# Attention heads of a graph layer: high halves cast by a transfer, one comparison in two heads moved from VectorE to ScalarE, and a second 0/1 matrix for one source tile

### Which function is being tuned?

```python
x = x + gnn(layernorm(x), adj, ...)          # N = 2048, D = 512, 16 heads of 32
x = x + ffn(layernorm(x)[None], ...)[0]      # shared expert and 16 routed experts, top 2

# gnn:
seq = (x @ W_seq).reshape(N, H, DH)
scores = leaky_relu(score1[:, :, None] + score2[:, None, :], 0.2)
attn = softmax(scores + (1.0 - adj)[None] * MASK_VAL, axis=-1)
hidden = einsum('hij,jhd->ihd', attn, seq).reshape(N, D)
out = elu(hidden @ W_out + b_out)
```

### What was edited?

The high half is made by a casting transfer that GpSimd issues, once TensorE has finished the first sums of the head before and VectorE has written `g32`. `HARD` has 19 tiles in four heads instead of 21. For source tile 7 VectorE also writes `apart`, the xor of `pick` and `mask`: the edges that are not picked. With it the matmuls of tile 7 take 66 columns with `pick` and the 66 negated columns with `apart` in place of `mask`. The operand array `g` is laid out part by part (high, low, negated), no longer tile by tile. One semaphore of the layer norm is replaced by a step counter.

```diff
-HARD = [[2, 5, 7, 10, 12, 14], [2, 5, 8, 11, 14], [2, 5, 8, 11, 14], [2, 5, 8, 11, 14]]
+HARD = [[2, 5, 8, 11, 14], [2, 5, 8, 11, 14], [2, 5, 8, 11, 14], [3, 6, 10, 13]]
+APART = 7
...
+    def gpsimd(pool):
+        for h in range(H):
+            wait_from(pool, first_summed, h - 1)
+            pool.wait_ge(weighted, (h + 1) * 4)
+            pool.dma_start(g[h % 2][:, 0], g32[:]).then_inc(high_ready, 16)
...
-        def high_part(h):
-            act.wait_ge(weighted, (h + 1) * 4)
-            act.activation(g[h % 2][:, :, 0:GW], g32[:], ACT.Copy).then_inc(high_ready, 1)
...
-            dve.wait_ge(high_ready, h + 1)
-            dve.tensor_tensor(g[q][:, :, GW:2 * GW], g32[:], g[q][:, :, 0:GW], ALU.subtract).then_inc(low_ready, 1)
+            dve.wait_ge(high_ready, 16 * (h + 1))
+            dve.tensor_tensor(g[q][:, 1], g32[:], g[q][:, 0], ALU.subtract).then_inc(low_ready, 1)
...
+        def set_apart(h):
+            wait_from(dve, apart_used, h)
+            last = soft_before(h) + SOFT[h % 4].index(APART) + 1
+            dve.wait_ge(over_used, last)
+            dve.tensor_tensor(apart[:].bitcast(I32), pick[APART % RING][:].bitcast(I32), mask_words[:, APART, :],
+                              ALU.bitwise_xor).then_inc(apart_ready, 1)
...
+                if j == APART:
+                    set_apart(h)
...
+            if j == APART:
+                pe.wait_ge(apart_ready, h + 1)
             for t in range(*tiles):
                 r, out = place(h, t)
-                of_pick = pe.matmul(out, pick[j % RING][:, t * P:(t + 1) * P].bitcast(F8),
-                                    operands[:, j, 0:2 * GW],
+                out = out.rearrange("p (s c) -> p s c", s=2)
+                upper = pick[j % RING][:, t * P:(t + 1) * P].bitcast(F8)
+                lower = apart[:, t * P:(t + 1) * P].bitcast(F8) if j == APART else mask[:, j, t * P:(t + 1) * P]
+                cols = DH + 1 if j == APART else GW
+                of_pick = pe.matmul(out[:, :, 0:cols], upper, operands[:, 0:2, j, 0:cols],
                                     start=(j == 0 and r == 0), stop=False, skip_group_check=True)
-                of_mask = pe.matmul(out.rearrange("p (s c) -> p s c", s=2)[:, :, DH + 1:GW],
-                                    mask[:, j, t * P:(t + 1) * P],
-                                    operands[:, j, 2 * GW:3 * GW].rearrange("p (s c) -> p s c", s=2),
+                of_mask = pe.matmul(out[:, :, DH + 1:GW], lower,
+                                    operands[:, 2, j].rearrange("p (s c) -> p s c", s=2),
                                     start=False, stop=(j == T - 1), skip_group_check=True)
...
-            keep["g"] = [asb(f"g{q}", [P, T, G_COLS], F16) for q in range(2)]
+            keep["g"] = [asb(f"g{q}", [P, 3, T, GW], F16) for q in range(2)]
```

More of the change, by code:

```diff
@@ L11 @@
 GW = 2 * (DH + 1)
-G_COLS = 3 * GW
 PER_BANK = 3
@@ L173, in attention_operands @@
     v_made = sem("v_made")
-    moments_ready, rstd_ready = sem("moments_ready"), sem("rstd_ready")
+    moments_ready = sem("moments_ready")
     var_ready = sem("var_ready")
@@ L402, in vector @@
     def vector(dve):
+        rstd_at = []
         def moments(t):
@@ L420, in invert @@
             dve.wait_ge(std_ready, group + 1)
-            dve.reciprocal(rstd[:, lo:hi], std[:, lo:hi]).then_inc(rstd_ready, 1)
+            rstd_at.append(dve_step.did(dve.reciprocal(rstd[:, lo:hi], std[:, lo:hi])))
         def norm(t):
             q = t % 2
-            dve.wait_ge(rstd_ready, t // STATS_GROUP + 1)
+            dve.wait_ge(dve_step.sem, rstd_at[t // STATS_GROUP])
             wait_from(dve, xn_low, t - 1)
@@ L534, in attention_heads @@
     pick = [sb(f"pick{r}", [P, N], U8) for r in range(RING)]
+    apart = sb("apart", [P, N], U8)
     acc_first = [ps(f"acc_first{q}", [P, FIRST // PER_BANK, 512], F32) for q in range(2)]
@@ L541, in attention_heads @@
     g_ready = sem("g_ready")
+    apart_ready, apart_used = sem("apart_ready"), sem("apart_used")
     over_ready = sem("over_ready")
@@ L647, in split_out @@
             act.activation(keep["wr"][0][:], keep["wr_raw"][:], ACT.Copy, scale=WS).then_inc(out_high, 1)
-        high_part(0)
         for h in range(H):
@@ L664, in scalar @@
                     copy_first(h - 1)
-                if n == HIGH_AT and h + 1 < H:
-                    high_part(h + 1)
                 if h == 0 and n < T - FINISH_LATE:
@@ L697, in low_part @@
             q = h % 2
-            dve.wait_ge(high_ready, h + 1)
-            dve.tensor_tensor(g[q][:, :, GW:2 * GW], g32[:], g[q][:, :, 0:GW], ALU.subtract).then_inc(low_ready, 1)
+            dve.wait_ge(high_ready, 16 * (h + 1))
+            dve.tensor_tensor(g[q][:, 1], g32[:], g[q][:, 0], ALU.subtract).then_inc(low_ready, 1)
             dve.wait_ge(low_ready, h + 1)
-            dve.tensor_scalar(g[q][:, :, 2 * GW:3 * GW].rearrange("p t (s c) -> p t s c", s=2),
-                              g[q][:, :, 0:2 * GW].rearrange("p t (s c) -> p t s c", s=2)[:, :, :, DH + 1:GW],
+            dve.tensor_scalar(g[q][:, 2].rearrange("p t (s c) -> p t s c", s=2),
+                              g[q][:, 0:2, :, DH + 1:GW].rearrange("p s t c -> p t s c"),
                               -1.0, None, ALU.mult).then_inc(g_ready, 1)
+        def set_apart(h):
[4 more added lines that the diff above has]
+                              ALU.bitwise_xor).then_inc(apart_ready, 1)
         def fold_later(h):
@@ L899, in tensor @@
             for j in range(LEAD):
-                of_pick, _ = weigh(h, j, laters)
+                of_pick, of_mask = weigh(h, j, laters)
                 of_pick.then_inc(pick_used, 1)
+                if j == APART:
+                    of_mask.then_inc(apart_used, 1)
             if h < H - 1:
@@ L907, in tensor @@
                 finish_laters(h, True)
-    return sync, scalar, vector, tensor
+    return sync, scalar, vector, tensor, gpsimd
 def output_projection(nc, ctx, sem, io, dram, keep):
@@ L1847, in _ @@
             operands[1](pool)
+            heads[4](pool)
             feeding[1](pool)
```

### Where does the old version spend its time?

One profiled execution on the slowest core, in us unless ns is written; L12 is line 12 of the kernel. 1 busy time (PEld: TensorE's weight loads), 2 busy tenths in 40 slices (PEclk: granted clock), 3 DMA queues, 4 the chain that ended last, 5 costly groups with the idle time before them and its releaser, 6 DMA issues.

```text
span 1102.8 us, 33478 instructions
## 1 busy us (share of the span) xinstructions
PE 1043.2 (95%) x14424; PEld 868.0 (79%) x14424; DVE 847.7 (77%) x1455; ACT 689.7 (63%) x728; POOL 120.3 (11%) x179
## 2 busy tenths in 40 slices
PE   4899989999999999997889999999999999999997
PEld 4766989999999999963366778778778777876775
DVE  5649899999999999966878846677667667674564
ACT  3646999999999999935534035556555555553000
POOL 4000000000000000011100012111211211210740
PEclk9999999999999999998989999999999999999999
DMA  9950112231131213138671326777877777777851
GB/s 255 108 143 8 41 40 79 79 79 41 41 79 46 75 41 79 41 68 231 152 229 59 115 78 223 247 242 245 252 228 232 242 235 249 254 241 234 248 171 39
DMA packets 97892, 159.63 MB, mean 145 GB/s; under 512 B 38720, under 2 KB 38720, under 8 KB 95680
## 3 DMA queue, kind: packets, MB, share of 16 engines
q1 hardware_dynamic: 89520, 133.88, 38.7%
q0 software_dynamic: 8224, 23.60, 10.0%
HBM read 140.55 MB, written 21.10 MB: 147 GB/s over the span
## 4 chain that ended last, share of the span: by engine, by line
PE 63%; DVE 17%; ACT 10%; issue 6%; DMA 3%; SPq 1%; DVEq 0%; ACTq 0%
PE p_gate_up L1392 20%; PE p_expert_gate_up L1392 10%; PE p_down L1416 9%; ACT over L657 7%; PE acc_later L864 5%; PE p_expert_down L1392 5%; PE acc_later L867 3%; DVE own L767 3%; DVE pick L787 3%; PE p_b L263 2%; PE p_y L982 2%; PE p_x_turned L1426 2%; DVE pick L792 2%; PE acc_first L864 2%; PE p_w L300 1%
## 5 line engine op out<-in xcount | busy, mean ns | idle before, releaser
L657 ACT ACTIVATE over<-a_row,neg_b 128x2048 int8<-128x2048 f32 x172 | 332.2, 1997 | 0.0
L1392 PE MATMUL p_gate_up<-x_parts,w_shared_parts 128*128 128x256 f16 x2112 | 248.5, 275 | 2.2 <-issue 2.1
L864 PE MATMUL acc_later<-g,pick 128*128 128x132 f16 x2560 | 235.8, 221 | 3.6 <-DVE pick L787 3.4
L1392 PEld LDWEIGHTS p_gate_up<-x_parts,w_shared_parts 128*128 128x128 f16 x2112 | 206.6, 99 | 37.6 <-issue 2.6
L864 PEld LDWEIGHTS acc_later<-g,pick 128*128 128x128 fp8e4 x2560 | 233.1, 99 | 3.9 <-DVE pick L787 3.6
L867 PE MATMUL acc_later<-g,mask 128*128 128x66 f16 x2560 | 235.3, 197 | 0.0
L867 PEld LDWEIGHTS acc_later<-g,mask 128*128 128x128 fp8e4 x2560 | 232.9, 98 | 0.0
L1535 ACT ACTIVATE silu<-p_gate_up 128x256 f32<-128x256 f32 x88 | 33.8, 384 | 185.6 <-PE p_gate_up L1392 185.6
L864 PE MATMUL acc_first<-g,pick 128*128 128x132 f16 x1536 | 144.4, 221 | 3.3 <-DVE pick L787 3.1
L864 PEld LDWEIGHTS acc_first<-g,pick 128*128 128x128 fp8e4 x1536 | 139.6, 99 | 5.7 <-DVE pick L787 4.8
L867 PE MATMUL acc_first<-g,mask 128*128 128x66 f16 x1536 | 143.5, 196 | 0.0
(11 more groups left out here) (197 smaller groups left out, 1285.7 us busy)
## 6 DMA issues: line engine op xcount, KB each, us to landing
w_raw<-in_w_gate_up SPq DMA_DIRECT2D x43, 1024.0 KB, 5.8
w_raw<-in_w_down SPq DMA_DIRECT2D x42, 512.0 KB, 5.6
a_row<-a_rows SPq DMA_DIRECT2D x16, 1024.0 KB, 4.7
y_rows<-y_out SPq DMA_DIRECT2D x40, 256.0 KB, 5.7
w_raw<-in_w_shared SPq DMA_DIRECT2D x11, 768.0 KB, 6.2
x<-in_x SPq DMA_DIRECT2D x8, 1024.0 KB, 7.9
mask<-in_adj_t POOLq DMA_DIRECT2D x16, 256.0 KB, 20.6
xn_rows<-rows SPq DMA_DIRECT2D x16, 256.0 KB, 2.6
```

The costliest lines, as they stand in the source:

```text
L657: act.activation(over[o % OVER][:], a_row[h % 2][:], ACT.Sign, scale=-1.0, bias=keep["neg_b"][:, h * T + j:h * T + j + 1]).then_inc(over_r ...
L864: of_pick = pe.matmul(out, pick[j % RING][:, t * P:(t + 1) * P].bitcast(F8), operands[:, j, 0:2 * GW], start=(j == 0 and r == 0), stop=Fal ...
L1392: mm = pe.matmul(out_ap, lhs(a, c), rhs(b, c), start=(n == 0), stop=(n == 3 * count - 1))
```

### How long did it take before?

| what | us |
|---|---|
| time of three runs, median (lowest, highest) | 1104.13 (1098.27, 1104.85) |
| the profiled execution's own time | 1104.57 |
| its span in the profile | 1102.8 |
| TensorE busy in the span | 1043.2 |
| VectorE busy | 847.7 |
| ScalarE busy | 689.7 |
| GpSimd busy | 120.3 |
| comparison on ScalarE (L657), mean of one, 172 times | 2.00 |
| comparison on VectorE (L767), mean of one, 84 times | 1.28 |
| AND with the mask on VectorE (L787), mean of one | 0.68 |
| high half on ScalarE (L621), median of one, 16 times, first start 77.8 | 1.08 |
| low half on VectorE (L699), median of one | 1.25 |
| negated part on VectorE (L701), median of one | 0.46 |
| copy of the first sums by ScalarE in the head around 320 us (L632), end | 318.3 |
| start of the low half in the same stretch of the next head | 326.5 |
| row load `a_row` (1024 KB), issue to landing | 5.9 |

### Did it help?

About level: a run takes 0.36% more time than it did.

The changed kernel takes 1107.53 us (median of 15 runs, 1103.78 to 1110.44) against 1104.13 us before (median of 15). The ratio is 1.0036, with a 95% interval of 1.0024 to 1.0048: about 4 us slower, clear of the noise and well under 1%. The profiled execution has a span of 1105.6 us, 2.8 us more than before.

A forecast was written before the change was run, and what follows sets the result against it. The head stage was taken as bound by TensorE, VectorE and ScalarE almost in step. 1104.1 - 5 (net head saving) + 1 (late transfers) + 3.4 (later start) = 1103.5 us; predicted 1103 us, range 1096 to 1114.

The forecast's parts named there:

- within 1%: Whole kernel: chance 0.78 of a time within 1% of before, against 0.07 faster and 0.15 slower by over 1%.
- VectorE's side of the sum: Head stage: VectorE loses 8 comparisons of 1.28 us, gains 16 xors of 0.68 us, 0.6 us more; 5 us gained, not 6.
- an idle time of 6 us: Head stage: VectorE has about 0.9 us idle in 50 us, roughly 6 us over the 375 us.
- TensorE's saving: Source tile 7: the first matmul falls from 132 to 66 columns, 23 ns less, 256 times, 5.9 us.
- ScalarE's exchange of work: Head stage: ScalarE loses 16 copies of 1.08 us and gains 8 comparisons of 2.0 us, 1.3 us less work.
- The 1 us for late transfers: Steady heads: the casting transfer has several microseconds before the subtraction reading it; 1 us counted for occasional lateness.
- The start: Ahead of head 0: transfer data ready near 84 instead of 79 us, so VectorE's mask fills end 3.4 us later.
- All on the path: Ahead of head 0: the whole 3.4 us delay counts, since the first picks wait for the last mask fill.
- The rival of the prediction: All 4096 pairs: first matmul's operand in two pieces costs some 5 ns each, 20 us, about 1124 us; slower chance 0.15.

### Why was the prediction wrong?

The forecast was 1103 us, a tiny gain, with chances on "within 1%". The measured time, 1107.53 us, is within 1% of before and in the range of 1096 to 1114, but clearly slower (ratio 1.0036, interval 1.0024 to 1.0048), so the direction was wrong.

**Main cause.** For source tile 7 of each head VectorE makes a second 0/1 matrix by an xor, and TensorE cannot go on until it is done. The xor costs VectorE 0.80 us in each head (a turn with the same 16 picks and five comparisons, without any wait, took 22.73 us before and 23.53 us in the changed kernel), and so makes VectorE longer in these heads than TensorE, which by its measured pairs needs 23.1 us for a head without the short matmuls and about 22.6 us with them. TensorE waited for the xor in all 16 heads, 19.1 us in all. With the second matrix taken out of the changed kernel the head stage fell from 387.2 to 380.3 us and the kernel to 1103.53 us, ratio 1.0001. With the second matrix and the new operand layout, but the old division of all other work, the stage rose from 383.0 to 389.4 us, ratio 1.0062.

The place of the xor counts as well. Tile 7 is the last of the eight that TensorE needs before it can go on to the other target tiles, and the end of a head's sums releases a copy on ScalarE that stands ahead of comparisons for the next head. With the same xor and the same matmuls at tile 9, which TensorE needs later, the stage was 381.3 us and the ratio 0.9996. Some of that difference is an earlier start of the heads; against a run with tile 7 and the earliest start (stage 385.5 us) 4.2 us are left. Over eight steady heads the xor at tile 7 costs 3.0 us, and 1.3 us at tile 9: there a little over half of its price is its place, and the rest is VectorE's full program.

**The step that failed** is VectorE's side of the sum: "VectorE loses 8 comparisons of 1.28 us and gains 16 xors of 0.68 us: 0.6 us more. I therefore count 5 us gained, not 6." It added VectorE's work over all heads and set it against an idle time of 6 us averaged over the stage. But every head has its xor, and only two of four heads lose a comparison; in heads of five comparisons with no wait the turn grew by the whole 0.80 us (0.68 us of work and a gap, because the xor reads the pick made just before it). In every fourth head VectorE has one comparison fewer, but ScalarE then has twelve and is the full engine (24.3 us without a wait), so what VectorE saves there is not gained. Nor did the sum ask whether TensorE waits for the xor at its place. Instead of 5 us gained, the stage lost 6.4 us when the second matrix was added by itself.

**TensorE's saving itself was right, and a little low.** I counted 23 ns for each of 256 pairs, 5.9 us. A pair fell from 90 to 62 ns, 7.2 us in all. Nothing of it came through: with the xor at tile 9, where it is not waited for, TensorE waited 14.1 us for picks instead, and the stage was 1.0 us longer than with no second matrix at all.

**ScalarE's exchange of work** (16 copies out, 8 comparisons in) and the transfer together show no net harm in the heads. Without the second matrix, but with both of them and the new layout, the stage was 2.7 us shorter than before. How much of that belongs to each was not separated; the shorter pairs of the new layout alone (91.3 to 90.1 ns, 4096 times) would be 4.9 us, an estimate from the two windows at the end, so the full ScalarE in every fourth head may well take some of it back. The 1 us for late transfers was not needed: the median transfer took 3.0 us, and VectorE waited for one only ahead of head 0.

**The start** was called rightly in kind and too small in size. I counted a transfer of 5.9 us from 77.8 us and a delay of 3.4 us. It took 8.4 us, from 76.0 us, beside the row loads and the load of the output weights; the heads began 4.4 us later in the changed kernel, and 1.9 us later in the profile of the kernel without the second matrix, where the transfer took 7.8 us. Most of the difference lies in the counts that TensorE makes for the mask fills. In the changed kernel it idled 2.4 us ahead of their second half, the granted clock then fell to 0.50 from 88 to 90 us, and 32 matmuls took 8.77 us; in the other it idled 1.8 us, the clock stayed at 1.00, and they took 7.08 us. "All on the path" was too strong: with head 0's high half back on ScalarE the heads began at 99.0 us, yet the kernel's ratio stayed at 1.0033 (1.0016 to 1.0049), so a gain at the end of the kernel is not shown; by the two intervals it is at most some 3 us.

**The rival of the prediction**, that an operand in two pieces would cost 20 us, did not happen. In the window measured a pair took 90.1 ns with the new layout against 91.3 ns before, so slightly less, not more.

**Where the rest went.** The heads end 8.6 us later, the profiled span only 2.8 us, the median 3.4. The part behind the heads took from 615 to 621 us in the seven profiles, in no order with the changes. In the kernel before, one block of 12 projection matmuls, from 509.2 us, took 4.97 us with the granted clock at 0.52, against 2.60 us at 1.00. I take this to belong to single executions; I have not settled how much of a later end is always given back.

### What carries over to other kernels?

Engines that are all 97% busy can take turns at being the full one. An idle time averaged over a stage is then not free to spend: follow one head from an instruction to the same instruction of the next, and see for each turn which engine waits for nothing. Here 0.80 us more on VectorE lengthened its full turns by 0.80 us, although it had a few per cent of idle time on average. A saving on another engine counts only where that engine is the full one. Where the engines do wait for each other, the place of an instruction counts too: before giving one tile extra work, choose a tile that the consumer needs late. Here tile 9 instead of tile 7 was worth 4.2 to 5.9 us of the stage.

### What did the runs show of the hardware?

The layout of the operands changed TensorE's pace, which I had not expected. Here are windows of 250 us of the kernel before and then of the one without the second matrix, which issues the same matmuls:

```profile
180.00:430.00 250.00, 248.20 (x5438) 246.73 (x5436) 245.57 (x386) 244.30 (x157) 0.00 (x0) 1.00 0.22 60
```

```profile
180.00:430.00 250.00, 246.11 (x5466) 243.90 (x5463) 241.90 (x384) 246.36 (x153) 6.57 (x10) 1.00 0.29 72
```

Busy time by pair is 248.20 / 2719 = 91.3 ns before and 246.11 / 2733 = 90.1 ns with the high, low and negated parts stored apart. The profile's own duration of the 66-column matmul with `mask` has a median of 197 ns before and 193 ns in all kernels with the new layout, with or without transfers. Why is open.

The same casting transfer of 264 KB took 3.0 us as a median over the heads of the changed kernel and 8.4 us ahead of head 0, beside three loads of 1024 KB and one of 256 KB.

An instruction on VectorE that reads the result of the one just before it started late: pick 7 began at 304.45 us and the xor at 305.24, 0.79 us later, while independent instructions of that length follow each other by 0.60 us.
